# Moving two additions per step from TensorE's accumulation to GpSimd in a fused graph kernel

**Profiler page.** How to read it: one execution, slowest core, us unless ns; L and a number is a source line. 1 busy time by engine, 2 the same in 40 slices (tenths; PEclk the granted TensorE clock), 3 DMA queues, 4 the chain that set the end, 5 groups by cost and what they waited for, 6 DMA issues and landing times.

```text
span 3998.3 us, 53227 instructions
## 1 busy us (share of the span) xinstructions
PE 3549.0 (89%) x17640; PEld 1190.2 (30%) x17689; DVE 3473.3 (87%) x3580; ACT 960.3 (24%) x1875; POOL 1948.1 (49%) x1280
## 2 busy tenths in 40 slices
PE   6999999999999999999999999999999999996555
PEld 2222222222222222222222222222222222223555
DVE  4998998988988988998889889889898898896777
ACT  2222222222222222222222222222222222211555
POOL 4545555555555455465555555554555555532000
PEclk9999999999999999999999999999999999998666
DMA  5601101101001011010010010110110100103887
GB/s 175 217 16 17 20 12 21 17 14 21 15 17 18 15 17 18 15 21 17 12 22 15 16 19 15 17 17 15 20 18 12 21 16 16 19 9 122 295 293 261
DMA packets 110235, 193.28 MB, mean 48 GB/s; under 512 B 14848, under 2 KB 78080, under 8 KB 110080
## 3 DMA queue, kind: packets, MB, share of 16 engines
q1 hardware_dynamic: 63168, 144.73, 10.7%
q0 software_dynamic: 47040, 48.21, 7.7%
HBM read 112.60 MB, written 80.28 MB: 48 GB/s over the span
## 4 chain that ended last, share of the span: by engine, by line
PE 66%; DVE 18%; issue 11%; DMA 3%; ACT 2%; SPq 0%; DVEq 0%; POOL 0%; ACTq 0%; POOLq 0%
PE banks L745 15%; PE banks L760 14%; PE banks L737 9%; DVE arena L631 6%; PE banks L723 5%; PE banks L800 4%; DVE prior L575 4%; PE banks L752 4%; PE banks L793 4%; PE banks L732 3%; DVE arena L623 2%; DMA arena<-xQ_dram 2%; PE banks L808 2%; DVE arena L613 2%; PE banks L797 1%
## 5 line engine op out<-in xcount | busy, mean ns | idle before, releaser
L631 DVE TENSOR_TENSOR arena<-banks,RX 128x3072 f32<-128x3072 f32 x392 | 1313.1, 3350 | 48.0 <-PE banks L738 46.0
L370 POOL TENSOR_TENSOR arena<-arena 128x1024 f32<-128x1024 f32 x196 | 464.9, 2372 | 1200.8 <-DVE arena L623 1200.8
L745 PE MATMUL banks<-arena,W 128*64 128x512 f32 x3136 | 865.7, 631 | 0.0
L760 PE MATMUL banks<-arena,sum 128*32 128x512 f32 x4704 | 812.2, 640 | 0.1
L623 DVE TENSOR_TENSOR arena<-banks,RX 128x1536 f32<-128x1536 f32 x392 | 687.6, 1754 | 32.0
L618 DVE TENSOR_TENSOR arena<-banks,RX 128x1024 f32<-128x1024 f32 x392 | 478.7, 1221 | 226.2 <-PE banks L723 222.0
L613 DVE TENSOR_TENSOR arena<-banks,RX 128x1024 f32<-128x1024 f32 x392 | 477.0, 1217 | 99.3 <-ACT RX L469 94.6
L737 PE MATMUL banks<-RX,WT 64*128 64x512 f32 x784 | 486.5, 703 | 22.6 <-DVE arena L618 22.5
L738 PE MATMUL banks<-XT,WT 64*128 64x512 f32 x784 | 486.5, 703 | 0.0
L372 POOL TENSOR_TENSOR arena<-arena 128x1024 f32<-128x1024 f32 x196 | 463.3, 2364 | 15.4
L469 ACT ACTIVATE RX<-banks 128x512 f32<-128x512 f32 x343 | 205.2, 598 | 925.3 <-PE banks L800 501.6
(11 more groups left out here) (77 smaller groups left out, 3345.3 us busy)
## 6 DMA issues: line engine op xcount, KB each, us to landing
acc<-zeros SPq DMA_DIRECT2D x49, 640.0 KB, 9.4
arena<-acc SPq DMA_DIRECT2D x49, 640.0 KB, 5.7
out_dram<-arena SPq DMA_DIRECT2D x49, 640.0 KB, 3.4
arena<-xT_dram SPq DMA_DIRECT2D x49, 512.0 KB, 4.6
rows<-srcT_dram SPq DMA_DIRECT2D x49, 256.0 KB, 3.3
arena<-xQ_dram SPq DMA_DIRECT2D x49, 128.0 KB, 5.2
G<-x_dram,icur POOLq DMA_INDIRECT x196
XI<-x_dram,icur POOLq DMA_INDIRECT x196, 2.6
```

What stands on the lines that cost most here:

```text
L370: pool.tensor_tensor(q, PB[:, g:g + 2, 0, :], PB[:, g:g + 2, 1, :], ALU.add).then_inc(q_half, 1)
L631: dve.tensor_tensor(ZZ[:, h, :, :].rearrange("p (n k) e -> p n k e", n=2), high[:, 0:2, 0:T].rearrange("p n (k e) -> p n k e", k=1) .to_br ...
L745: last = pe.matmul(acc0[64 * q:64 * q + 64, 0:T], W000[:, 4 * s + i, :], PA[:, s % 2, i, :], start=(s == 0 and half == 0), stop=False)
L760: last = pe.matmul(acc1[32 * k:32 * k + 32, 0:T], sum4[:, 28 - 4 * s:60 - 4 * s], ZZ[:, s % 2, 3 * n + k, :], start=(s == 0 and n == 0), s ...
```

**Timings so far.**

| what | before |
|---|---|
| profiled execution, its time | 4000.11 us |
| its span | 3998.3 us |
| TensorE matmul busy | 3549.0 us (89%) |
| VectorE busy | 3473.3 us (87%) |
| GpSimd busy | 1948.1 us (49%) |
| ScalarE busy | 960.3 us (24%) |
| idle of VectorE before line 618, ended by TensorE's fill (line 723) | 222.0 of 226.2 us |
| idle of VectorE before line 613, ended by ScalarE's copy of the last feature product | 94.6 of 99.3 us |

**Reference program.**

```python
def _tp(x0, x1, y0, y1, w000, w011, w101, w110):
    out0 = (einsum('eu,ev,uvw->ew', x0, y0, w000) + INV_SQRT3 * einsum('euk,evk,uvw->ew', x1, y1, w110)) / sqrt(fan0)
    out1 = (einsum('eu,evk,uvw->ewk', x0, y1, w011) + einsum('euk,ev,uvw->ewk', x1, y0, w101)) / sqrt(fan1)
...
m0, m1 = _tp(xj0, xj1, e0, e1, wm000, wm011, wm101, wm110)
msgs = _merge(m0 + d0, m1 + d1)
agg = segment_sum(msgs, row, num_segments=N)
u0, u1 = _tp(x0, x1, a0, a1, wu000, wu011, wu101, wu110)
return node_features + _merge(u0 + ud0, u1 + ud1)
...
x = _layernorm(x + _L0_gnn_ref(x, edge_index, edge_attr_4, ...))
```

**Change tried.** After each last multiplication of a step GpSimd adds the second T matrix's products to the first's for two of the three components, in place. TensorE then sums four operands instead of six: two added ones, and the two of the third component, which go into one column group each. All four are done in one set of four groups of 32 columns, and wait for GpSimd's addition instead of VectorE's multiplication. acc1 and U1 grow to 128 partitions, and the transposition at the end of a tile becomes a product with a constant matrix that adds the third and fourth group. GpSimd's other work is dealt out anew over the steps, and the two halves of the component sums stand around the new addition in odd steps.

```diff
@@ -60,6 +60,7 @@
         "c_eyeb": (np.eye(128), "bfloat16"),
         "c_eye": (np.eye(128), "float32"),
         "c_fold": (p[:, None] % 64 == np.arange(64)[None, :], "float32"),
+        "c_place": (np.where(p[:, None] < 96, p[:, None], p[:, None] - 32) == np.arange(96)[None, :], "float32"),
         "c_sum": (np.arange(60)[None, :] == 28 + p[:, None] // 32, "float32"),
         "c_earlier": (p[None, :] < p[:, None], "float32"),
         "c_dump": (N + p[:, None], "float32"),
...
@@ -156,7 +158,7 @@
         flat_arena = arena[:, :, :].rearrange("p n e -> p (n e)")
 
         U0 = sb("U0", [128, T])
-        U1 = sb("U1", [96, T])
+        U1 = sb("U1", [128, T])
         UL = sb("UL", [P, J, C])
         rows = sb("rows", [P, J, P], i32)
         srcf = sb("srcf", [P, J])
...
@@ -360,46 +363,61 @@
                 pool.indirect_dma_start(acc, bass.IndirectOffsetOnAxis(ap=sidx[:, j:j + 1], axis=0), UL[:, j, :], None,
                                         compute_op=ALU.add).then_inc(scattered, 16)
 
-            def add_components(t, m, fresh):
+            def add_t(t, s):
+
+                pool.wait_ge(made, op_after(t, s, 3))
+                z = ZZ[:, s % 2, :, :]
+                pool.tensor_tensor(z[:, 0:2, :], z[:, 0:2, :], z[:, 3:5, :], ALU.add).then_inc(z_made, 1)
+
+            def add_components(t, m, fresh, step):
 
                 g = 2 * (m % 2)
                 q = QB[:, m % 2, :, :]
-                pool.wait_ge(made, op_after(t, 2 * m + 1, 2))
-                if not (fresh and m < 2):
-                    pool.wait_ge(q_used, t * (S // 2) + (m - 1))
-                pool.tensor_tensor(q, PB[:, g:g + 2, 0, :], PB[:, g:g + 2, 1, :], ALU.add).then_inc(q_half, 1)
-                pool.wait_ge(q_half, t * (S // 2) + (m + 1))
-                pool.tensor_tensor(q, q, PB[:, g:g + 2, 2, :], ALU.add).then_inc(q_made, 1)
+                if step == 0:
+                    pool.wait_ge(made, op_after(t, 2 * m + 1, 2))
+                    if not (fresh and m < 2):
+                        pool.wait_ge(q_used, t * (S // 2) + (m - 1))
+                    pool.tensor_tensor(q, PB[:, g:g + 2, 0, :], PB[:, g:g + 2, 1, :], ALU.add).then_inc(q_half, 1)
+                else:
+                    pool.wait_ge(q_half, t * (S // 2) + (m + 1))
+                    pool.tensor_tensor(q, q, PB[:, g:g + 2, 2, :], ALU.add).then_inc(q_made, 1)
 
             def body(t, back, front):
                 pos = body_pos(t, back, front)
                 first = isinstance(t, int) and t == 1
                 f, b, fresh = t + 1, t - 1, not back
                 gathers = front and not (isinstance(t, int) and t + 2 >= TILES)
+                if back:
+                    add_t(b, S - 1)
                 if front:
                     rest_x(f, 0)
                     rest_x(f, 1)
-                add_components(t, 0, fresh)
-                if front:
-                    features(f, pos)
-                add_components(t, 1, fresh)
-                if gathers:
-                    gather_start(t + 2, pos)
-                    gather(0)
-                if back:
-                    scatter(b, 0, pos, first)
-                if gathers:
-                    gather(1)
-                if back:
-                    scatter(b, 1, pos)
-                add_components(t, 2, fresh)
-                if gathers:
-                    gather(2)
-                    gather(3)
-                if back:
-                    scatter(b, 2, pos)
-                    scatter(b, 3, pos)
-                add_components(t, 3, fresh)
+                for s in range(S):
+                    if s % 2 == 1:
+                        add_components(t, s // 2, fresh, 0)
+                    if s < S - 1:
+                        add_t(t, s)
+                    if s % 2 == 1:
+                        add_components(t, s // 2, fresh, 1)
+                    if s == 1 and front:
+                        features(f, pos)
+                    if s == 3 and gathers:
+                        gather_start(t + 2, pos)
+                        gather(0)
+                    if s == 3 and back:
+                        scatter(b, 0, pos, first)
+                    if s == 4:
+                        if gathers:
+                            gather(1)
+                            gather(2)
+                        if back:
+                            scatter(b, 1, pos)
+                    if s == 5 and gathers:
+                        gather(3)
+                    if s == 5 and back:
+                        scatter(b, 2, pos)
+                    if s == 6 and back:
+                        scatter(b, 3, pos)
 
             gather_start(0)
             for j in range(J):
...
@@ -492,7 +511,7 @@
                 act.wait_ge(z_used, b * S + S)
                 act.wait_ge(q_used, b * (S // 2) + S // 2)
                 act.activation(U0[:, :], acc0[:, 0:T], copy).then_inc(acc_evac, 1)
-                act.activation(U1[:, :], acc1[0:96, 0:T], copy).then_inc(acc_evac, 1)
+                act.activation(U1[:, :], acc1[:, 0:T], copy).then_inc(acc_evac, 1)
 
             def body(t, par, back, front):
                 pos = body_pos(t, back, front)
...
@@ -754,12 +773,11 @@
                 last.then_inc(q_used, 1)
 
             def sums(t, s):
-                pe.wait_ge(made, op_after(t, s, 3))
-                for n in range(2):
-                    for k in range(3):
-                        last = pe.matmul(acc1[32 * k:32 * k + 32, 0:T], sum4[:, 28 - 4 * s:60 - 4 * s],
-                                         ZZ[:, s % 2, 3 * n + k, :], start=(s == 0 and n == 0),
-                                         stop=(s == S - 1 and n == 1))
+
+                pe.wait_ge(z_made, t * S + (s + 1))
+                for c, n in ((0, 0), (1, 1), (2, 2), (3, 5)):
+                    last = pe.matmul(acc1[32 * c:32 * c + 32, 0:T], sum4[:, 28 - 4 * s:60 - 4 * s],
+                                     ZZ[:, s % 2, n, :], start=(s == 0), stop=(s == S - 1))
                 last.then_inc(z_used, 1)
 
             def piece(name, t, par, pos):
...
@@ -803,7 +821,7 @@
                         j, o = 2 * n + q, q * C
                         if name[1] == "l":
                             pe.matmul(aux[:, o:o + F0], U0[:, cols(j)], fold[:, :], start=True, stop=True)
-                            last = pe.transpose(aux[:, o + F0:o + C], U1[:, cols(j)], eye[0:96, 0:96])
+                            last = pe.matmul(aux[:, o + F0:o + C], U1[:, cols(j)], place[:, :], start=True, stop=True)
                         else:
                             last = pe.matmul(aux[:, o:o + C], same[:, j, :], UL[:, j, :], start=True, stop=True)
                 last.then_inc(aux_ready, 1)
```

More of the change, by code:

```diff
@@ L105, in tail_pos, with build @@
     return Pos((TILES - 1) * NAUX + (2 * NFRONT - NAUX) + len(BACK), BACK)
-def build(nc, x, xT, xQ, idx, srcT, attr, wm, w000, w110, wt, wl, c_sel, c_eyeb, c_eye, c_fold, c_sum,
+def build(nc, x, xT, xQ, idx, srcT, attr, wm, w000, w110, wt, wl, c_sel, c_eyeb, c_eye, c_fold, c_place, c_sum,
           c_earlier, c_dump, out):
@@ L125, in build @@
         fold = sb("fold", [128, 64])
+        place = sb("place", [128, 3 * F1])
         sum4 = sb("sum4", [128, 60])
@@ L197, in build @@
         q_half, q_made = sem("q_half"), sem("q_made")
+        z_made = sem("z_made")
         a_used, z_used, q_used = sem("a_used"), sem("z_used"), sem("q_used")
@@ L211, in build @@
         n_out = [sem(f"n_out{b}") for b in range(NB)]
-        NCONST = 7 * 16
+        NCONST = 8 * 16
         srcT_rows = srcT.rearrange("(t j) p -> t j p", j=J)
@@ L227, in _ @@
                          (sel[:, :, :].rearrange("p a b -> p (a b)"), c_sel),
-                         (fold[:, :], c_fold), (sum4[:, :], c_sum), (earlier[:, :], c_earlier), (dump[:, :], c_dump)):
+                         (fold[:, :], c_fold), (place[:, :], c_place), (sum4[:, :], c_sum), (earlier[:, :], c_earlier), (dump[:, :], c_dump)):
                 sp.dma_start(d, c).then_inc(consts_in, 16)
@@ L418, in _ @@
             body(TILES - 1, True, False)
+            add_t(TILES - 1, S - 1)
             tail = tail_pos()
@@ L893 @@
 _INS = ["x", "xT", "xQ", "idx", "srcT", "attr", "wm", "w000", "w110", "wt", "wl",
-        "c_sel", "c_eyeb", "c_eye", "c_fold", "c_sum", "c_earlier", "c_dump"]
+        "c_sel", "c_eyeb", "c_eye", "c_fold", "c_place", "c_sum", "c_earlier", "c_dump"]
 def weight_layouts(w):
```

**Forecast.** TensorE was taken to bound all steps but VectorE's step 1; GpSimd's late additions add 1.3 us, reductions 2.1, together 3.4 us a tile, 160 us over 48 tiles, less a little slack: 4,130 us, 8 times in 10 between 4,030 and 4,220.

**Effect.** Change in run time: +11.7%.

The changed kernel takes 4464.34 us (median of four runs, 4462.2 to 4468.18), beside 3998.34 us for the kernel before on the same chip: ratio 1.1166, 95% interval 1.1146 to 1.1185. It is 466 us slower.

The account below looks back on a forecast made before the run.

Parts of the forecast that it names:

- TensorE bounds most of the loop: All but step 1 of a tile's eight: shorter sums give back at most 6.4 us a tile, VectorE's work stopping it near 3,740 us.
- GpSimd is crowded from step 3 to step 6: GpSimd's in-order additions, gathers and scatters from step 3's first component sum to step 6's addition take 36 us.
- 37 us from the end of step 3 to the next tile's first multiplication: GpSimd's queue, then 3.8 us for step 6's sums, the last feature product and its copy, before the next tile multiplies.
- Steps 0 to 3 at VectorE's pace: Four times 7.25 us plus 7.9 us of index work and small waits; a tile 74 us, 1.3 us more.
- 2.1 us more for the reductions: VectorE's four index reductions, 1.95 us each beside GpSimd's larger additions and 0.91 us otherwise, add 2.1 us a tile.
- Slack would take a little off: A little taken off the 160 us over 48 tiles, for slack the forecast could not see.
- The other side: Late sums hide behind VectorE's 3.35 us multiplication, only shorter sums count: near 3,800 us; chance of a faster kernel 0.11.

**Why the prediction was wrong in size.**

The forecast was slower, 4,130 us; measured are 4464.34 us, 1.117 times the kernel before. The main cause is VectorE's index work, the small operations in steps 0 to 2 of a tile that prepare the scatter's indices: while GpSimd adds, they are held until its instruction ends. That makes some 290 of the 466 us. With the index work put into a stretch where GpSimd rests, in both kernels, the change costs 178 us (3914.62 against 3737.04). The other cause, which the forecast had in the main, is that the added operands come late to TensorE: with GpSimd's gathers issued earlier the changed kernel took 350 us less (4113.96). The shorter sums give back part of this; alone they are worth 245 us (3753.81). The three, some 395 us together, don't quite add up to 466.

- *TensorE bounds most of the loop, and eight sum matmul records in place of twelve give 0.9 us a step, at most down to 3,740 us.* Right in the sums: they went from 1.92 to 1.06 us, and with the shorter sums alone, the second matrix's products of two components left out, the kernel took 3753.81 us. That this is so near 3,740 is in part luck, as the figure doesn't come out of the forecast's own terms: 48 times 6.4 us less are some 3,690, and VectorE's 65 us a tile would allow some 3,630.
- *GpSimd is crowded from step 3 to step 6, with 36 us of work in its order.* Right: it took 36.5 us, with one wait of 0.9 us for data. That the lateness is a cause is shown: with the same gathers issued earlier, TensorE's wait for the additions fell from 293.6 to 29.8 us and the kernel took 4113.96 us.
- *37 us from the end of step 3 to the next tile's first multiplication.* Measured 38.5 us (2072.59 to 2111.11). The forecast let step 6's sums start when their addition ends. That was at 2105.86, but they started 1.5 us later without waiting for it, as TensorE was behind: after a wait of 4.2 us for the operands of step 5 its sums took 1.94 us instead of 1.07 and the next product 2.08 instead of 1.13, at a granted clock of 0.53.
- *Steps 0 to 3 at VectorE's pace, with index work as before and 2.1 us more for the reductions.* This is the step that failed. The forecast allowed 39 us from a tile's first multiplication to the end of its step 3; measured are 44.9 (2111.11 to 2155.96). It took the reductions alone as held and put the other index operations at no extra time. The reductions grew by less than forecast, 1.4 us a tile: one of the four ran free, in 0.28 us, and the other three took 2.0 to 2.5. The rest grew by 5.0 us: the comparisons went from 0.28 to 0.75 us on average, the last index sum from 0.16 to 2.21, and the copy and another small operation grew too. Index work rose from 7.3 to 13.7 us a tile, 6.4 more instead of 2.1. Nor was 0.91 us a reduction's own time: it takes 0.29 us where GpSimd rests, so the kernel before was already paying, and with its index work moved it took 3737.04 us. The remaining 1.6 us are in the main VectorE's waits for TensorE in steps 1 and 2, 0.5 and 1.9 us in this tile, where the forecast left some 0.6; one reason is that TensorE stood idle for 5.9 us, beside step 1's index work, and then had a granted clock of 0.50 for 4.7 us.
- *Slack would take a little off.* It did not. As I read the timelines, both delays lie in stretches that follow one another in a tile, held index work in steps 0 to 2 and late sums in step 6, so they add.
- *The other side, that late sums hide behind VectorE's 3.35 us multiplication, near 3,800 us.* The sums of step 4 did, as their wait was 0.87 us; those of step 5, 4.2 us late, did not: VectorE stood idle for 5.3 us.

What stays open: how much of TensorE's lower clock is in each of the two causes was not taken apart. With the index work moved in the changed kernel, VectorE's wait before its fourth multiplication fell from 114.6 to 20.6 us, so some of the slow matmuls of step 2 seem to belong to the held index work. Nor was a kernel run with both the index work and the gathers moved.

**What to carry to other kernels.**

Work moved to GpSimd is not free for VectorE, even where no data joins them: with GpSimd's additions on a scratch buffer that nobody read, this kernel took 216 us more. Look at which VectorE instructions with SBUF inputs alone run beside it, and compare their longest and shortest durations for one shape; a small operation that takes many times its shortest duration and ends just behind GpSimd's instruction was probably held by it, and moving it where GpSimd rests shows whether it was. Before adding to an engine that works in order, lay its queue out stretch by stretch against the times at which its products are wanted: GpSimd's busy share of 49% before the change said nothing of the four steps in which its work came late. If a wait on a late engine is taken away, ask which of its other products is wanted next.

**What the runs showed of the hardware.**

In the timeline of the changed kernel VectorE gets one held operation through for each GpSimd instruction, at the border between two: three reductions of 0.29 us in a row took 2.46, 2.43 and 1.97 us, the lengths of the three GpSimd instructions beside them (2.35, 2.40, 1.94). So the price here went by the number of small operations and the length of GpSimd's instructions, not by the elements of VectorE's: an operation on 128x4 elements went from 0.16 to 2.26 us. GpSimd's additions paid almost nothing there (2.35 and 2.40 us, and 2.37 in step 3 where no index operation runs). A plain VectorE copy of 128x4 elements with one SBUF input was held too (0.16 us before, 0.69 on average after); in the tile shown it took 1.06 us and ended at 2035.74, and the GpSimd instruction beside it at 2035.72.
